# Second layer of a graph network: a tile's first gathers and the last turning of counts put ahead of the transform before them

### Which function is being tuned?

```python
def _L0_gnn_ref(node_feat, ..., src, dst, etype):
    h = node_feat @ W_emb + b_emb
    norm = _edge_norm(etype, dst, h.dtype)
    for l in range(L):                       # L = 2
        W = jnp.einsum('rb,bdf->rdf', w_coe[l], bases[l])
        T = jnp.einsum('nd,rdf->rnf', h, W)
        msg = T[etype, src] * norm
        agg = jax.ops.segment_sum(msg, dst, num_segments=N)
        h = agg + h @ self_loop[l]
        h = bn_gamma[l] * (h - bn_mean[l]) * jax.lax.rsqrt(bn_var[l] + BN_EPS) + bn_beta[l]
        h = jax.nn.relu(h)
    return h

x = _layernorm(x + _L0_gnn_ref(x, ...), axis=-1)
```

### Which lines change?

On TensorE, the first gathers of the next tile and the seventh turning of counts come between the last scatters of a tile and its transform; the last tile has no next one and stands outside the loop. On VectorE, the seventh segment's move and penalty come in the next tile, after the targets of its second batch.

```diff
-        TURN_AT = {1: 0, 3: 1, 5: 2, 7: 3, 9: 4, 11: 5, 12: 6}
+        TURN_AT = {1: 0, 3: 1, 5: 2, 7: 3, 9: 4, 11: 5}
+        LAST_TURN = NSEG - 1
         PIECE_AT = {0: 0, 1: 1, 4: 2, 6: 3, 9: 4}
-        MOVE_AT = (3, 5, 7, 9, 11, 12, 12)
+        MOVE_AT = (3, 5, 7, 9, 11, 12)
...
-                e.wait_ge(hl_made, NSEG)
-                with e.Fori(0, NT) as t:
-                    gather(t, 0)
+                def tile(t, final):
                     for b in range(1, NB):
                         gather(t, b)
                         scatter(t, b - 1)
                         if b in TURN_AT:
                             turn_counts(t, TURN_AT[b])
                     scatter(t, LASTB)
+                    if not final:
+                        gather(t + 1, 0)
+                    turn_counts(t, LAST_TURN)
                     transform(t)
+
+                e.wait_ge(hl_made, NSEG)
+                gather(0, 0)
+                with e.Fori(0, NT - 1) as t:
+                    tile(t, False)
+                tile(NT - 1, True)
...
                         targets(t, b, first)
+                        if b == 1 and not first:
+                            move_counts(t - 1, LAST_TURN)
                         if b == OSLOTS - 2 and not first:
                             close(t - 1)
-                        for g in range(NSEG):
-                            if MOVE_AT[g] == b:
-                                move_counts(t, g)
+                        if b in MOVE_AT:
+                            move_counts(t, MOVE_AT.index(b))
...
                 with e.Fori(1, NT) as t:
                     tile(t, False)
+                move_counts(NT - 1, LAST_TURN)
                 close(NT - 1)
```

### What does the profiler show before the change?

One profiled execution on the slowest core, in us unless ns is written; L12 is line 12 of the kernel. 1 busy time (PEld: TensorE's weight loads), 2 busy tenths in 40 slices (PEclk: granted clock), 3 DMA queues, 4 the chain that ended last, 5 costly groups with the idle time before them and its releaser, 6 DMA issues. The chain is left out here.

```text
span 5986.3 us, 157212 instructions
## 1 busy us (share of the span) xinstructions
PE 4286.0 (72%) x54120; PEld 3243.5 (54%) x54121; DVE 4198.1 (70%) x9549; ACT 1875.1 (31%) x2646; POOL 2481.3 (41%) x2045
## 2 busy tenths in 40 slices
PE   5666666666666666665888888888793566666697
PEld 2344554455544544453666666666452566666687
DVE  4377777777777777776666666666206899999833
ACT  2111111111111111112555555555001455555500
POOL 0477666666666666660000000000000677777400
PEclk8878877888778777887999999999896788888899
DMA  5444444444444444444777777776781444444388
GB/s 197 164 132 131 128 126 127 128 128 122 119 128 126 127 127 127 128 121 155 229 229 227 230 229 228 228 230 210 268 263 70 158 150 150 150 150 150 114 277 253
DMA packets 701388, 1008.75 MB, mean 169 GB/s; under 512 B 147635, under 2 KB 607774, under 8 KB 688126
## 3 DMA queue, kind: packets, MB, share of 16 engines
q1 hardware_dynamic: 618290, 779.49, 40.9%
q0 software_dynamic: 56448, 115.72, 7.6%
q10 hardware_dynamic: 26572, 112.71, 4.9%
HBM read 728.15 MB, written 279.47 MB: 168 GB/s over the span
## 5 line engine op out<-in xcount | busy, mean ns | idle before, releaser
L619 POOL DMA_INDIRECT f_rows<-table,f_recs x1715 | 1685.0, 982 | 926.2 <-issue 622.2
L710 PE MATMUL f_acc<-f_rows,f_hot 128*128 128x264 f32 x3430 | 1127.8, 490 | 743.9 <-DVE f_rows L946 714.8
L710 PEld LDWEIGHTS f_acc<-f_rows,f_hot 128*128 128x128 f32 x3430 | 811.0, 246 | 952.9 <-issue 481.8
L1994 PE MATMUL a_psum<-state_and_spare,a_weights 128*128 (+1 forms) x4802 | 649.9, 305 | 303.3 <-POOL a_weights L1944 152.4
L1944 POOL TENSOR_TENSOR a_weights<-a_powers,a_counts 128x896 f32<-128x896 f16 x245 | 724.3, 2963 | 332.7 <-ACT a_powers L2034 306.6
L1994 PEld LDWEIGHTS a_psum<-state_and_spare,a_weights 128*128 128x128 f32 x4802 | 639.6, 220 | 317.0 <-issue 212.2
L1186 ACT ACTIVATE g_grow<-g_gps 128x1024 f16<-128x1024 f32 (+1 forms) x637 | 630.5, 990 | 520.0 <-PE g_gps L1125 520.0
L1141 PE MATMUL g_zps<-g_ohot,g_grow 32*128 32x256 f16 x19992 | 661.2, 269 | 0.0
L1108 POOL DMA_INDIRECT g_grow<-high_low_rows,g_lcur x49 | 54.5, 1112 | 1424.9 <-DVE g_lcur L1262 1310.5
L1141 PEld LDWEIGHTS g_zps<-g_ohot,g_grow 32*128 32x128 f16 x19992 | 458.9, 93 | 154.2 <-issue 124.3
L1230 DVE TENSOR_SCALAR g_ohot<-count,slot_target 128x256 f16<-128x256 f16 x2499 | 522.6, 280 | 0.3 <-PE g_zps L1141 0.2
(11 more groups left out here) (273 smaller groups left out, 5929.2 us busy)
## 6 DMA issues: line engine op xcount, KB each, us to landing
f_rows<-in_edge_attr SPq DMA_DIRECT2D x343, 320.0 KB, 3.2
g_srow<-slot_sources SPq DMA_DIRECT2D x245, 320.0 KB, 4.5
counts_by_source_f<-state_and_spare ACTq DMA_DIRECT2D x49, 1568.0 KB, 7.0
state_and_spare<-counts_by_source_f SPq DMA_DIRECT2D x343, 224.0 KB, 2.5
counts_by_destination_f<-state_and_spare SPq DMA_DIRECT2D x343, 224.0 KB, 2.9
no_edge_penalty<-g_pen SPq DMA_DIRECT2D x343, 224.0 KB, 3.1
s_ring<-counts_by_destination_f SPq DMA_DIRECT2D x98, 784.0 KB, 4.3
a_pen<-no_edge_penalty SPq DMA_DIRECT2D x49, 1568.0 KB, 10.1
```

The source lines that it names most:

```text
L619: e.indirect_dma_start(out=rows[:, j, 0:D], out_offset=None, in_=k.table_d[0], in_offset=bass.IndirectOffsetOnAxis(ap=recs[:, j, 4:5].bitc ...
L710: m = e.matmul(acc[:, 0:GW], hot[:, j, :], rows[:, j, :], start=j == 0, stop=j == SLOTS - 1)
L1994: m = e.matmul(psum[:, 4 + i // 3, i % 3 * (D + 4):i % 3 * (D + 4) + D + 1], weights[:, j, i * P:(i + 1) * P], k.msg[:, bass.ds(hb * SEG + ...
```

### How fast was the old version?

| What | Before |
|---|---|
| Time, median of 3 runs | 5994.14 us (5991.57 to 5995.65) |
| Profiled execution, its own time | 5988.14 us |
| Its span | 5986.3 us, 157212 instructions |
| Busy, whole span | PE 72%, PEld 54%, DVE 70%, ACT 31%, POOL 41% |
| Stretch 3200 to 3800 us, inside the second layer (600 us) | PE 518.62, DVE 412.75, ACT 344.04, POOL 23.44 us busy; granted TensorE clock 1.00 |

### Faster or slower?

Change in run time: -1.4%.

| | Before | After |
|---|---|---|
| Time, median of 4 runs each | 5994.9 us (5991.57 to 6001.48) | 5911.74 us (5905.11 to 5914.37) |
| Ratio to before, 95% interval | | 0.9858 (0.9841 to 0.9875) |
| Profiled execution, its own time / its span | 5988.14 / 5986.3 us | 5911.12 / 5909.4 us |
| Stretch 3200 to 3800 us: PE / DVE / ACT busy | 518.62 / 412.75 / 344.04 us | 553.41 / 438.24 / 366.15 us |

A forecast was written before the change was run, and what follows sets the result against it. TensorE was taken to set the second layer's pace, idling at each tile's end in a chain through ScalarE twice. Saving 1.55 us at 48 boundaries gives 74 us: 5994 - 74 = 5920 us, range 5905 to 5945.

The forecast's parts named there:

- Main cause: Second layer, tile's end: gathers and last turning fill TensorE's 1.13 us wait ahead of the transform; second gathers follow it directly.
- VectorE's order: Second layer, tile's end: with move and penalty behind it, VectorE's selection runs near 3420.7, ending near 3421.2 as last scatters end.
- The size per boundary: Second layer: net about 1.55 us gained per tile boundary, 48 boundaries, 74 us in all.
- Nothing else in the program moves: Rest of the program: no change in time outside the second layer's stage, so 5994 - 74 = 5920 us.
- The way to slower: Second layer: VectorE gets late, TensorE waits some 2 us per tile; 5994 + 48 x 0.5 = 6018 us; slower 0.03.

### Why was the prediction right?

It said 5920 us (5905 to 5945), faster; the kernel took 5911.74 us, 83 us less than before.

**Main cause, right.** At a tile's end TensorE had waited twice for ScalarE: 1.13 us for the copy of the tile's sums ahead of the transform, and, as the next tile's first gathers came only behind the transform, 1.12 us for the copy of the gathered rows. The prediction put the gathers and the last turning into the first wait. With them there, the gathered rows are copied while the transform runs, and the second gathers follow it directly, 1.71 us sooner after the start of the copy of the sums. The second layer fell from 1368.8 to 1279.4 us, 1.86 us for each of 48 boundaries, and that is the gain.

**VectorE's order, right, and needed.** VectorE makes the selection that the first gathers use. The prediction had it ready just as the last scatters end, because the move of the turned counts and the penalty made from them go behind it. In the profile the selection ended at 3434.06, the last scatters at 3434.07, and the gathers ran at 3434.12. With the gathers ahead but VectorE's order and the turning's place unchanged, TensorE waited 1.43 us for the selection, and the kernel took 5951.52 us: 1.10 us per boundary instead of 1.86. With TensorE's work ahead, turning first, and VectorE in its old order, the wait was 2.20 us and the kernel took 6062.25 us, slower than before: the wait used up the gain, and the lower clock that followed it in two tiles of three cost 1.08 us per boundary more. With the gathers left behind the transform, and the turning ahead of it and VectorE's move put off, it took 5987.26 us, 0.14 us per boundary. So 1.10 come from the gathers, 0.14 from the turning, and the other 0.6 only from both with VectorE's move put off. How much of the 0.6 needs the turning's new place is not shown: no run put the move off and the gathers ahead with the turning in its old place.

**The size per boundary was too small: 1.55 us forecast, 1.86 measured.** The forecast was that gathers and turning (about 1.2 us of work in 1.1 us of wait) would delay the transform by up to 0.1 us, that the second gathers would come when the transform's 2.05 us are over, 1.57 us sooner than before, and that the last scatters, free of the turning, would give 0.1 us back. The transform was not delayed at all: it starts 1.08 us after the start of the copy of the sums before and after, because the rows overlap (gathers at 3434.12, turning at 3434.57, transform at 3435.20). The second gathers started 1.89 us after the transform's start and not 2.05 us; the rows of before already had 1.88 us from the transform to the gathers behind it (3422.47 to 3424.35). So they came 1.71 us sooner, and the last scatters' freedom gave 0.14 us. 48 x 0.31 = 15 us more gain.

**"Nothing else in the program moves" was wrong by about as much in the profile.** Behind the second layer the change took 1807.1 us, before 1793.1 us. Setting the last tile outside TensorE's loop puts its instructions into the program twice (29 packets on the instruction queue against 24). Done alone, with the old order of work, that made VectorE's wait at the barrier behind the layer 10.8 us instead of 7.0, and the matmuls of the next stage, the sums to the source nodes, 267.2 instead of 263.5 us; with the new order and the last tile inside the loop they were back at 7.1 and 263.2 us. Some 8 of the 14 us are this. The other 6 are the attention stage, which took from 962 to 978 us from profile to profile, of different and of equal kernels. In the end times the 8 us show in one pair of kernels and not in the other: without the second copy the change took 5914.10 and 5906.60 us, with it 5912.94 and 5909.07 us on the same chip; with VectorE moving all seven turned segments it was 5841.34 and 5841.56 us without and 5851.77 us with it.

**That 5920 us came so near is in part luck.** The two errors, 15 us of gain and up to 14 us of loss left out, nearly cancel in the profile: its span is 76.9 us shorter, where 74 were forecast and the second layer alone gained 89.4. The medians differ by 83 us, as the profiled execution of the kernel before was one of its faster ones (5988.14 us, median 5994.9).

**The way to slower did not come.** The prediction's rival was that VectorE, with move, penalty and two batches of targets ahead of the closing of the tile before, gets late. It was not: none of the waits of TensorE's matmuls in 600 us of the layer ends with VectorE. When VectorE took over three more moves per tile, from ScalarE, the first gathers did wait 0.3 us per tile for its selection, but the kernel still fell to 5841 us.

### What carries over to other kernels?

Where an engine waits twice on the same helper at a tile's end, put the next tile's first work into the first wait. Here that gained the second wait plus that work (1.12 + 0.60 us, measured 1.71), but only because what feeds the work was made ready as early; so reorder the feeding engine in the same edit, and price both orders. A half-done reorder can be worse than none: here TensorE, made to wait in order behind a selection that was not ready, lost the whole gain to that wait, and to a lower clock in two tiles of three 1.08 us per tile more. After such a change look again at what the waits name: here it was ScalarE's copies inside the tile, and giving its three moves to VectorE brought another 57 to 73 us.

### What did the runs show of the hardware?

In the kernel in which TensorE waited 2.20 us in every tile, the transform behind that wait ran at a lower clock in 13 of 20 tiles (2.84 to 3.58 us; one of 3.48 us had a granted clock of 0.52, the level of 1.2 GHz) and at the full clock in every third tile (1.95 us; granted clock 1.00). After the waits of 1.13, 1.12 and 1.43 us in the other kernels it took 1.95 to 2.05 us. Where TensorE's program held a tile's instructions a second time behind the loop, the next stage started later and slower: the sums to the source nodes took 267 to 270 us in place of 263 to 264, with a wait of about 4 us that no semaphore explains, and the barrier ahead of them, which TensorE's sequencer released, 3 us more. The attention stage, with the same code in all kernels, took from 962 to 978 us from one profile to the next.
